# Widening the bf16 stationary operands of scores and maxima to 128 columns in a cross-attention kernel

## The chip, the cores and the metric

The kernel runs on one core of a Trainium2 chip. The metric is the device time of one execution in microseconds; lower is better. Times are medians of several executions, and the profile is one further execution recorded by the hardware profiler.

## What is computed

A layer of cross attention followed by a block of attention and experts, on `x` of 32 x 56 x 128 with a context of 32 x 1500 x 128. The change touches the cross attention alone, and of that the scores and their row maxima:

```python
q = jax.nn.relu(queries @ Wq + bq)           # queries = layernorm(x), 32 x 56 x 128
k = jax.nn.relu(keys @ Wk + bk)              # keys = values = context, 32 x 1500 x 128
v = jax.nn.relu(values @ Wv + bv)
q, k, v = (_split_heads(q), _split_heads(k), _split_heads(v))   # 16 heads of 8
scores = jnp.einsum('bhqd,bhkd->bhqk', q, k) / jnp.sqrt(jnp.float32(dk))
attn = jax.nn.softmax(scores, axis=-1)
y = jnp.einsum('bhqk,bhkd->bhqd', attn, v)
x = x + relu(y @ Wo + bo)                    # then the feed-forward block on layernorm(x)
```

## The kernel before

The 32 batches have 1500 keys each, cut into three chunks of 500 (`CH`), so that there are 96 chunks (`NCH`). Six chunks, two batches, make one pass of the loop body (`PERIOD`); each of the six steps is written out, first and last pass stand outside the loop. Step `k` works on the scores of chunk n, the maxima of chunk n + 4, the values of n + 5 and the keys of n + 6.

Queries and keys are cut into three bf16 parts each, and the six products that matter are stacked along the contraction: a pair of heads takes 96 rows (`ROWS`). `k_stack` holds the stacked keys: 128 partitions, six chunks, eight pairs of heads, 500 columns in bf16. SyncE fills rows 0 to 95 by six DMAs a chunk (line 257); rows 96 to 98 are ones, against which `q_turn` carries the negated maximum of each query in three parts, so that the exponent comes out with the maximum taken off.

The two kinds of matmul that the change touches:

- `scores` (line 666): for each of four tiles of 125 keys (`TK`) and each of the eight pairs, the stationary operand is 99 rows by 125 columns of `k_stack`, and 112 columns of `q_turn` move. So there are 32 weight loads and 32 matmuls a chunk, 3072 in all. Four pairs fill one bank `s_bank`, which ScalarE turns into `probs` by one exponential (line 373).
- `max_scores` (line 683): for each pair the stationary operand is 96 rows by 112 columns of `q_max` and the 500 columns of the chunk move. There are eight a chunk, 768 in all. VectorE takes the row maximum of each bank `m_bank` (line 443); there are two such banks, so that the maximum matmul of a pair waits until VectorE has read that of two pairs earlier (`max_read`).

Beside them TensorE runs `pv` (line 699, twelve fp32 matmuls a tile with stationaries of 25 and 17 columns, in column tiles of the array), `keys` (715), `values` (725), and once a batch `max_rows` (744, which brings the negated maxima into rows: bf16 stationaries of 3 columns, 112 columns moving), `y_turn` (759, 762), `y_back` (771) and `out_proj` (779). Every engine works in its own program order; the order of TensorE is written by hand:

```python
scores(i, k, 0); max_scores(i, k, 0); pv(previous chunk, 3); max_scores(i, k, 1)
scores(i, k, 1); out_proj(i, k); max_scores(i, k, 2); pv(i, k, 0); max_scores(i, k, 3)
keys(i, k); max_scores(i, k, 4); values(i, k); max_scores(i, k, 5)
scores(i, k, 2); y_turn(i, k); max_scores(i, k, 6); pv(i, k, 1); max_rows(i, k)
scores(i, k, 3); max_scores(i, k, 7); pv(i, k, 2); y_back(i, k)
```

VectorE's order beside the eight maxima: `parts_of_max` (lines 561 to 567) at the head of every third step, the end of the previous batch (`finish_a`, `finish_c` from line 486, statistics to line 516, `finish_b`), and `values` (526, 530) between maxima 4 and 5. In the start GpSimd writes zeros and ones (lines 309 to 322), VectorE cuts the queries (`cut`, lines 608 to 610), and slots 3 to 5 of `k_stack` serve as scratch space (`early`) until that is over.

Of the kernel before, what the change touches and what calls it, by code (L numbers as in the profile page):

```python
# [26 lines left out]
HP = H // 2  # L27
PQ = 2 * SQ
CH = 500
TK = 125  # L30
NT = CH // TK
CPB = SK // CH
NCH = B * CPB
# [54 lines left out]
def cross_attention(nc, ins, t):  # L88
# [8 lines left out]
    with ExitStack() as ctx:  # L97
        def sb(name, shape, dt=F32):
            return ctx.enter_context(nc.sbuf_tensor(name, shape, dt))
# [4 lines left out]
        def sem(name):  # L104
            return ctx.enter_context(nc.semaphore(name))
# [3 lines left out]
        k_res = sb("k_res", [D, CH])  # L109
        kp = sb("kp", [D, 3, 3, CH], BF16)  # L110
        probs = sb("probs", [128, 3, H * SQ])
        q_max = sb("q_max", [ROWS, 2, HP * PQ], BF16)
        max_part = sb("max_part", [PQ, 2, HP, CPB])
        neg_max = sb("neg_max", [PQ, HP])
        max_res = sb("max_res", [PQ, HP])
# [40 lines left out]
        ident = sem("ident_ready")  # L156
        ones_ready = sem("ones_ready")
        ones_spread = sem("ones_spread")
        var_done = sem("var_done")
        std_done = sem("std_done")  # L160
        xn_done = sem("xn_done")
# [64 lines left out]
        @block.sync  # L226
        def _(sp):
            def load_ctx(i, k):
                n = at(i, k)
                if there(n):  # L230
                    if isinstance(n, int):
                        src = ins["ctx"][n]
                    else:
                        src = ins["ctx"][bass.ds(sp.snap(n), 1)].rearrange("o d s -> (o d) s")
                    if isinstance(n, int) and n < 3:
                        return
                    wait(sp, vals_done, n - 2)
                    sp.dma_start(cT[:, k % 3, :], src).then_inc(ctx_loaded[k % 3], 16)

            def step(i, k):  # L240
                if isinstance(i, int) and i < 0 and k >= 2:
                    sp.wait_ge(q_zero, 3)
                    sp.wait_ge(q_ready, G)
                    sp.wait_ge(q_cut, G)
                    for j in range(3 * (k - 2), 3 * (k - 1)):
                        stack_q(j // 2, j % 2, slice(B_FIRST, B), q_rest_stacked)
                load_ctx(i, k + 6)
                n = at(i, k + 5)
                if isinstance(n, int) and 1 <= n < PERIOD:
                    sp.wait_ge(ones_ready, 1)  # L250
                    sp.dma_start(t.k_stack[SHIFT:DEEP, n, :, :], t.k_stack[SHIFT:DEEP, 0, :, :])\
                        .then_inc(ones_spread, 16)
                if there(n):
                    wait(sp, scores_done, 2 * NT * (n - 5))
                    sp.wait_ge(kcut_ready, n + 1)
                    for s in range(NSLOT):
                        sp.dma_start(t.k_stack[s:ROWS:NSLOT, (k + 5) % PERIOD, :, :],
                                     kp[:, (k + 5) % 3, K_PART[s], :]).then_inc(stack_loaded[(k + 5) % PERIOD], 16)


            x_rows = ins["x"].rearrange("(n par) q d -> par q n d", par=2)

            def load_x(pairs, done):
                for par in range(2):
                    sp.dma_start(t.x[64 * par:64 * par + SQ, pairs, :], x_rows[par][:, pairs, :]).then_inc(done, 16)
                    sp.dma_start(t.x[64 * par + SQ:64 * par + 64, pairs, :], x_rows[par][0:64 - SQ, pairs, :])\
                        .then_inc(done, 16)

            load_x(slice(0, 4), x_first)
            for dst, src in ((wq[:, :], ins["Wq"]), (bq[:, :], ins["bq"]), (t.wk[:, :], ins["Wk"]),  # L270
                             (t.bk[:, :], ins["bk"])):
                sp.dma_start(dst, src).then_inc(wqk_in, 16)
            load_x(slice(4, PAIRS), x_in)
            for n in range(3):
                sp.dma_start(cT[:, n, :], ins["ctx"][n]).then_inc(ctx_loaded[n], 16)
            for dst, src in ((t.wv[:, :], ins["Wv"]), (t.wo[:, :], ins["Wo"]),
                             (bv_col[:, :], ins["bv"].rearrange("a d -> d a")),
                             (t.neg_bv[:, :], ins["bv"].partition_broadcast(128)),
                             (bo_row[:, :], ins["bo"].partition_broadcast(128))):
                sp.dma_start(dst, src).then_inc(w_in, 16)  # L280
            sp.wait_ge(q_zero, 1)

            def stack_q(s, h2, batches, done):
                r = 8 * NSLOT * h2 + s
                sp.dma_start(t.q_stack[r:8 * NSLOT * (h2 + 1):NSLOT, :, h2, batches, :]
                             .rearrange("p g b q -> p g (b q)"),
                             qp[64 * h2:64 * h2 + 64, Q_PART[s], batches, :].rearrange("p b q -> p (b q)"))\
                    .then_inc(done, 16)

            sp.wait_ge(q_ready, 1)  # L290
            sp.wait_ge(q_cut, 1)
            for s in range(NSLOT):
                for h2 in range(2):
                    stack_q(s, h2, slice(0, B_FIRST), q_stacked)
            step(-1, 0)
            steps(sp, step)

            for dst, src in ((t.g1[:, :], ins["g1"]), (t.g2[:, :], ins["g2"]), (t.ff_wq[:, :], ins["fWq"]),
                             (t.wvc[:, :], ins["Wvc"]), (t.ff_wo[:, :], ins["fWo"]), (t.wr[:, :], ins["Wr"]),
                             (t.ebias[:, :], ins["eb"].partition_broadcast(128))):  # L300
                sp.dma_start(dst, src).then_inc(ff_in, 16)
            for h in range(FH):
                sp.dma_start(t.wkc[:, h, :], ins["Wkc"]).then_inc(ff_in, 16)
            sp.wait_ge(w_in, 16 * 5)
            sp.wait_ge(ff_in, 16 * 11)

        @block.gpsimd
        def _(g):
# [8 lines left out]

            g.memset(t.k_stack[SHIFT:DEEP, 0, :, :].bitcast(U32), TWO_ONES).then_inc(ones_ready, 1)
            g.wait_ge(ones_ready, 1)
            for c in range(2):  # L320
                z = t.q_stack[:, 4 * c:4 * c + 4, :, B_FIRST:B, :].rearrange("p g h b q -> p (g h) (b q)")
                g.memset(z.bitcast(U32), 0).then_inc(q_zero, 1)
                g.wait_ge(q_zero, 2 + c)

            def step(i, k):
# [18 lines left out]
                if k % 3 == 0 and there(b, B):  # L344
                    if isinstance(b, int) and b in (0, 2):
                        g.wait_ge(q_stacked if b == 0 else q_rest_stacked, 16 * 2 * NSLOT)
                    g.tensor_copy(grid(q_max[:, kb % 2, :]), q_rows(b)).then_inc(qmax_ready, 1)
                b, kb = 2 * i + k // 3 + 1, k // 3 + 1
                if k % 3 == 1 and there(b, B):
                    g.tensor_copy(grid(t.q_turn[0:ROWS, kb % 2, :]), q_rows(b)).then_inc(qturn_ready, 1)  # L350
# [1 line left out]
            def grid(a):  # L352
                return a.rearrange("p (g q) -> p g q", q=SQ)
# [84 lines left out]
        def _(v):  # L438
# [196 lines left out]
            v.tensor_tensor(t.const_row[:, :], ps[4][:, 0:D], bo_row[:, :], ALU.add).then_inc(row_ready, 1)  # L635
            for c in range(1, G):
                cut(c)

            step(-1, 0)
            steps(v, step)  # L640
# [8 lines left out]
        def _(pe):  # L649
            def scores(i, k, tile):  # L650

                n = at(i, k)
                if not there(n):
                    return
                if k % 3 == 0 and tile == 0:
                    b = 2 * i + k // 3
                    if isinstance(b, int) and b == 0:
                        pe.wait_ge(ones_spread, 16 * (PERIOD - 1))
                    pe.wait_ge(qturn_ready, b + 1)
                    pe.wait_ge(shift_ready, 2 * (b + 1))  # L660
                for half in range(2):
                    j = 2 * NT * k + 2 * tile + half
                    wait(pe, probs_ready, 2 * NT * n + 2 * tile + half - 2)
                    for p in range(4):
                        g = 4 * half + p
                        m = pe.matmul(s_bank[j % 3][0:TK, PQ * p:PQ * (p + 1)],  # L666
                                      t.k_stack[0:DEEP, k % PERIOD, g, TK * tile:TK * (tile + 1)],
                                      t.q_turn[0:DEEP, k // 3 % 2, PQ * g:PQ * (g + 1)], start=True, stop=True)
                    m.then_inc(scores_done, 1)

            def max_scores(i, k, pair):
# [3 lines left out]
                if pair == 0:  # L675
# [4 lines left out]
                    if kk % CPB == 0:  # L680
                        pe.wait_ge(qmax_ready, 2 * i + kk // CPB + 1)
                wait(pe, max_read, HP * n + pair - 1)
                pe.matmul(m_bank[pair % 2][0:PQ, 0:CH], q_max[:, kk // CPB % 2, PQ * pair:PQ * (pair + 1)],  # L683
                          t.k_stack[0:ROWS, kk % PERIOD, pair, :], start=True, stop=True).then_inc(maxs_done, 1)

            def pv(i, k, tile):

# [154 lines left out]
def program(nc, ins, out):  # L842
    with ExitStack() as ctx:
# [17 lines left out]
        with ExitStack() as attn:  # L861
# [7 lines left out]
            t.neg_bv = sa("neg_bv", [128, D])  # L869
            t.wo = sa("wo", [D, D])  # L870
            t.const_row = sa("const_row", [128, D])
            t.k_stack = sa("k_stack", [128, PERIOD, HP, CH], BF16)
            t.q_turn = sa("q_turn", [128, 2, HP * PQ], BF16)
            t.v_aug = sa("v_aug", [TK, PERIOD, NT, VW])
            t.q_stack = sa("q_stack", [ROWS, HP, 2, B, SQ], BF16)
# [624 lines left out]
```

## Time and profile before

| | |
|---|---|
| median of 3 executions | 1100.05 us (1098.34 to 1100.95) |
| the profiled execution | 1100.74 us |
| its span, first to last instruction | 1099.0 us |
| TensorE matmuls, busy | 1008.4 us, 92% |
| TensorE weight loads, busy (beside matmuls) | 687.9 us, 63% |
| VectorE, busy | 862.7 us, 78% |
| ScalarE, busy | 590.6 us, 54% |
| GpSimd, busy | 408.2 us, 37% |
| first to last scores matmul | 85.8 to 927.3 us |

Busy is the time in which an engine has at least one instruction under way. A matmul's record lasts longer than its turn in the array: the records of neighbours overlap, and what a matmul costs in a stream is the distance from its start to the next one's. Where a timeline merges a run of x alike, that distance is (length of the run less the length of one) / (x - 1). [...]

### The profile page before, as it was taken

Reading aid. Unit: us, or ns where it says so; the run is one execution under the profiler, and the core shown is the slowest. Engines: PE = TensorE matmul, PEld = TensorE weight load, DVE = VectorE, ACT = ScalarE, POOL = GpSimd, SP = SyncE. Lnnn points to the kernel's source line nnn. Section 1 sums busy time; section 2 is a strip of 40 time slices with the busy share of each in tenths; the row PEclk is TensorE's granted clock in tenths of the full one; section 3 lists DMA queues with packets and bytes.
Section 4 is the critical chain, followed back from the end, with each engine's and each line's share of the span. In section 5 each row is a group of like instructions: output and inputs, shape, how many; then the busy total and the mean of one; then the engine's idle time right before and its main releaser. Section 6 shows DMA issues by size and latency. Waiting matters only on the chain. (4 is left out here: it accounts for less than half of the span.)

```text
span 1099.0 us, 31857 instructions
## 1 busy us (share of the span) xinstructions
PE 1008.4 (92%) x11130; PEld 687.9 (63%) x11130; DVE 862.7 (78%) x2029; ACT 590.6 (54%) x1169; POOL 408.2 (37%) x377
## 2 busy tenths in 40 slices
PE   1569999999999999999999999999999998588998
PEld 0336666666666666666666666666666666375665
DVE  7657777888777787877777788778787771888998
ACT  1216666666666666666666666666666656353221
POOL 5334444444444444444444444444444420201000
PEclk9869999999999999999999999999999999799999
DMA  3464444444444444444444444444444420000001
GB/s 81 100 179 109 122 114 114 112 116 114 119 115 119 115 118 116 112 112 112 112 114 115 118 115 118 116 118 116 114 112 112 112 66 1 22 2 1 23 22 33
DMA packets 109371, 106.07 MB, mean 97 GB/s; under 512 B 14215, under 2 KB 108551, under 8 KB 109334
## 3 DMA queue, kind: packets, MB, share of 16 engines
q1 hardware_dynamic: 109334, 105.58, 36.6%
q8 instruction: 23, 0.38, 0.1%
q14 instruction: 14, 0.11, 0.0%
HBM read 28.01 MB, written 0.92 MB: 26 GB/s over the span
## 5 line engine op out<-in xcount | busy, mean ns | idle before, releaser
L443 DVE TENSOR_REDUCE max_part<-m_bank 112x1 f32<-112x500 f32 x768 | 506.5, 674 | 147.8 <-PE m_bank L683 138.7
L373 ACT ACTIVATE probs<-s_bank 125x448 f32<-125x448 f32 x768 | 375.4, 541 | 188.8 <-PE s_bank L666 186.5
L683 PE MATMUL m_bank<-k_stack,q_max 96*112 96x500 bf16 x768 | 304.0, 398 | 27.0 <-DVE max_part L443 22.5
L337 POOL TENSOR_TENSOR kp<-k,kp 128x500 bf16<-128x500 f32 x96 | 109.5, 1140 | 480.0 <-ACT kp L397 400.4
L699 PE MATMUL y_sum<-probs,v_aug 125*25 125x168 f32 (+1 forms) x4608 | 256.8, 298 | 0.2 <-ACT probs L373 0.2
L666 PEld LDWEIGHTS s_bank<-q_turn,k_stack 99*125 99x125 bf16 x3072 | 226.7, 139 | 44.6 <-issue 21.4
L666 PE MATMUL s_bank<-q_turn,k_stack 99*125 99x112 bf16 x3072 | 247.8, 224 | 1.1 <-ACT q_turn L405 0.6
L699 PEld LDWEIGHTS y_sum<-probs,v_aug 125*25 125x25 f32 (+1 forms) x4608 | 136.6, 101 | 105.6 <-issue 65.3
L683 PEld LDWEIGHTS m_bank<-k_stack,q_max 96*112 96x112 bf16 x768 | 99.9, 130 | 108.4 <-issue 51.1
L393 ACT ACTIVATE k<-bank_b,bk 128x500 f32<-128x500 f32 x96 | 65.0, 677 | 167.0 <-PE bank_b L715 167.0
L725 PEld LDWEIGHTS bank_a<-wv,cT 128*125 128x125 f32 x768 | 101.9, 192 | 28.1 <-issue 24.2
L341 POOL TENSOR_TENSOR kp<-k_res,kp 128x500 bf16<-128x500 f32 x96 | 109.4, 1140 | 7.5
L338 POOL TENSOR_TENSOR k_res<-k,kp 128x500 f32<-128x500 f32 x96 | 109.1, 1137 | 0.0
L715 PE MATMUL bank_b<-cT,wk 128*128 128x500 f32 x192 | 101.0, 608 | 5.1 <-DMA cT<-in_ctx 5.1
L725 PE MATMUL bank_a<-wv,cT 128*125 128x128 f32 x768 | 102.1, 277 | 0.0
L526 DVE TENSOR_TENSOR v_aug<-bank_a,neg_bv 125x384 f32<-125x384 f32 x96 | 53.4, 557 | 20.8 <-PE bank_a L725 20.5
L397 ACT ACTIVATE kp<-bank_b,bk 128x500 bf16<-128x500 f32 x96 | 64.3, 670 | 0.0
L1290 ACT ACTIVATE th<-ff_bank 128x448 f32<-128x448 f32 x36 | 19.3, 542 | 61.4 <-PE ff_bank L1407 61.4
L1415 PEld LDWEIGHTS ff_bank<-w,hid 128*128 128x128 f32 x288 | 37.9, 194 | 18.0 <-issue 17.6
L715 PEld LDWEIGHTS bank_b<-cT,wk 128*128 128x128 f32 x192 | 37.7, 198 | 9.1 <-DMA cT<-in_ctx 6.0
L1415 PE MATMUL ff_bank<-w,hid 128*128 128x128 f32 x288 | 38.6, 278 | 3.8 <-DVE x L1187 3.8
L1187 DVE SCALAR_TENSOR_TENSOR x<-ff_bank,comb_e,x 128x128 f32<-128x128 f32 x144 | 40.1, 341 | 0.4 <-PE ff_bank L1415 0.3
(172 smaller groups left out, 807.1 us busy)
## 6 DMA issues: line engine op xcount, KB each, us to landing
k_stack<-kp SPq DMA_DIRECT2D x576, 125.0 KB, 2.4
cT<-in_ctx SPq DMA_DIRECT2D x96, 250.0 KB, 2.8
q_stack<-qp SPq DMA_DIRECT2D x12, 210.0 KB
w<-in_W SPq DMA_DIRECT2D x27, 64.0 KB, 1.9
out<-x SPq DMA_DIRECT2D x8, 112.0 KB
x<-in_x SPq DMA_DIRECT2D x2, 336.0 KB
x<-in_x SPq DMA_DIRECT2D x2, 112.0 KB
q_stack<-qp SPq DMA_DIRECT2D x12, 14.0 KB
```

The lines of the kernel that those rows point to most:

```text
L337: g.tensor_tensor(kp[:, k % 3, 1, :], k32[:, k % 2, :], kp[:, k % 3, 0, :], ALU.subtract)
L338: g.tensor_tensor(k_res[:, :], k32[:, k % 2, :], kp[:, k % 3, 0, :], ALU.subtract)\
L341: g.tensor_tensor(kp[:, k % 3, 2, :], k_res[:, :], kp[:, k % 3, 1, :], ALU.subtract)\
L373: a.activation(probs[0:TK, (NT * k + tile) % 3, HALF * half:HALF * (half + 1)], s_bank[j % 3][0:TK, 0:HALF], ACT.Exp, scale=SCALE).then_in ...
L393: a.activation(k32[:, k % 2, :], bank_b[:, 0:CH], ACT.Relu, bias=t.bk[:, 0:1])
L443: v.tensor_reduce(max_part[:, kk // CPB % 2, pair, kk % CPB:kk % CPB + 1], m_bank[pair % 2][0:PQ, 0:CH], AX_X, ALU.max).then_inc(max_read, 1)
L666: m = pe.matmul(s_bank[j % 3][0:TK, PQ * p:PQ * (p + 1)], t.k_stack[0:DEEP, k % PERIOD, g, TK * tile:TK * (tile + 1)], t.q_turn[0:DEEP, k ...
L683: pe.matmul(m_bank[pair % 2][0:PQ, 0:CH], q_max[:, kk // CPB % 2, PQ * pair:PQ * (pair + 1)], t.k_stack[0:ROWS, kk % PERIOD, pair, :], sta ...
L699: m = pe.matmul(y_bank[32 * col_tile:32 * col_tile + wd, col:col + SQ * cnt], t.v_aug[:, k % PERIOD, tile, vcol:vcol + wd], probs[0:TK, (N ...
L715: pe.matmul(bank_b[:, 0:CH], t.wk[:, :], cT[:, k % 3, :], start=True, stop=True).then_inc(keys_done, 1)
L725: m = pe.matmul(bank_a[0:TK, D * tile:D * (tile + 1)], cT[:, kk % 3, TK * tile:TK * (tile + 1)], t.wv[:, :], start=True, stop=True)
L1415: m = pe.matmul(down_bank[k % 2][:, D * n:D * n + D], hid[:, k % 3, 2 * n:2 * n + 2, :].rearrange("p n q -> p (n q)"), w2[:, k // G, :], s ...
```

## The change

Every stationary operand of `scores` and `max_scores` becomes 128 columns wide. A scores tile takes three columns more than its 125 keys: for tiles 0 to 2 these are the first keys of the next tile, for the last tile they are columns 500 to 502 of a row that is now 504 long (`KC`), whose four spare columns VectorE sets to zero once in the start. A maximum takes 16 columns more than its 112 queries: the next pair's, or for the last pair 16 zero columns that GpSimd writes once. The results have 128 rows in place of 125 and 112; ScalarE and VectorE read the same rows as before. The moving operands keep their 112 and 500 columns, and the counts of matmuls, exponentials, maxima and DMAs stay. The rows of `k_stack` that the DMAs write start 1008 bytes apart, not 1000; each piece is 1000 bytes as before. In the diff, left-out context is not marked.

```diff
@@ constants, tiles, semaphores
+KC = 504
+FULL = 128
-        q_max = sb("q_max", [ROWS, 2, HP * PQ], BF16)
+        q_max = sb("q_max", [ROWS, 2, HP * PQ + FULL - PQ], BF16)
+        pad_zero = sem("pad_zero")
-            t.k_stack = sa("k_stack", [128, PERIOD, HP, CH], BF16)
+            t.k_stack = sa("k_stack", [128, PERIOD, HP, KC], BF16)
@@ SyncE
-                        sp.dma_start(t.k_stack[s:ROWS:NSLOT, (k + 5) % PERIOD, :, :],
+                        sp.dma_start(t.k_stack[s:ROWS:NSLOT, (k + 5) % PERIOD, :, 0:CH],
                                      kp[:, (k + 5) % 3, K_PART[s], :]).then_inc(stack_loaded[(k + 5) % PERIOD], 16)
@@ GpSimd, start
             g.wait_ge(ones_ready, 1)
+            g.memset(q_max[:, :, HP * PQ:HP * PQ + FULL - PQ], 0.0).then_inc(pool, 1)
+            g.wait_ge(pool, 2)
@@ GpSimd, step
-                    g.tensor_copy(grid(q_max[:, kb % 2, :]), q_rows(b)).then_inc(qmax_ready, 1)
+                    g.tensor_copy(grid(q_max[:, kb % 2, 0:HP * PQ]), q_rows(b)).then_inc(qmax_ready, 1)
@@ VectorE, start
             for c in range(1, G):
                 cut(c)
+            v.wait_ge(q_cut, G)
+            v.memset(t.k_stack[0:ROWS, :, :, CH:KC], 0.0).then_inc(pad_zero, 1)
@@ TensorE, scores
                         pe.wait_ge(ones_spread, 16 * (PERIOD - 1))
+                        pe.wait_ge(pad_zero, 1)
-                        m = pe.matmul(s_bank[j % 3][0:TK, PQ * p:PQ * (p + 1)],
-                                      t.k_stack[0:DEEP, k % PERIOD, g, TK * tile:TK * (tile + 1)],
+                        m = pe.matmul(s_bank[j % 3][0:FULL, PQ * p:PQ * (p + 1)],
+                                      t.k_stack[0:DEEP, k % PERIOD, g, TK * tile:TK * tile + FULL],
                                       t.q_turn[0:DEEP, k // 3 % 2, PQ * g:PQ * (g + 1)], start=True, stop=True)
@@ TensorE, max_scores
-                pe.matmul(m_bank[pair % 2][0:PQ, 0:CH], q_max[:, kk // CPB % 2, PQ * pair:PQ * (pair + 1)],
-                          t.k_stack[0:ROWS, kk % PERIOD, pair, :], start=True, stop=True).then_inc(maxs_done, 1)
+                pe.matmul(m_bank[pair % 2][0:FULL, 0:CH], q_max[:, kk // CPB % 2, PQ * pair:PQ * pair + FULL],
+                          t.k_stack[0:ROWS, kk % PERIOD, pair, 0:CH], start=True, stop=True).then_inc(maxs_done, 1)
```

## Rows read from the trace of the kernel before

**Rows 1.** The page: span, then busy time, share and instructions of each engine.

```profile
span 1099.0 us, 31857 instructions
...
PE 1008.4 (92%) x11130; PEld 687.9 (63%) x11130; DVE 862.7 (78%) x2029; ACT 590.6 (54%) x1169; POOL 408.2 (37%) x377
```

**Rows 2.** The page, 40 slices of the span: busy tenths of TensorE, granted clock.

```profile
PE   1569999999999999999999999999999998588998
...
PEclk9869999999999999999999999999999999799999
```

**Rows 3.** Waits, 93.2 to 897 us: waiter, releaser, total us, times, longest.

```profile
ACT probs L373 <- PE s_bank L666: 175.0, 302, 2.0
...
DVE max_part L443 <- PE m_bank L683: 120.6, 289, 0.9
```

**Rows 4.** Groups by line, 93.2 to 897 us, TensorE: busy, mean ns, idle.

```profile
L683 PE MATMUL m_bank<-k_stack,q_max 96*112 96x500 bf16 x722 | 283.4, 393 | 12.0 <-DVE max_part L443 12.0
...
L666 PE MATMUL s_bank<-q_turn,k_stack 99*125 99x112 bf16 x2888 | 231.0, 223 | 0.0
L725 PE MATMUL bank_a<-wv,cT 128*125 128x128 f32 x720 | 93.4, 272 | 0.0
...
L744 PE MATMUL bank_b<-ident_b,max_cut 112*3 112x112 bf16 x120 | 10.8, 213 | 0.0
```

**Rows 5.** Timeline of TensorE's matmuls, 500 to 512 us: start, us, line, count.

```profile
499.88 1.04 PE L725 MATMUL bank_a<-wv,cT 128*125 128x128 f32 x8
...
500.97 0.62 PE L666 MATMUL s_bank<-q_turn,k_stack 99*125 99x112 bf16 x8
501.43 0.38 PE L683 MATMUL m_bank<-k_stack,q_max 96*112 96x500 bf16 x1
...
502.33 0.67 PE L666 MATMUL s_bank<-q_turn,k_stack 99*125 99x112 bf16 x8
...
506.20 0.42 PE L683 MATMUL m_bank<-k_stack,q_max 96*112 96x500 bf16 x1 [0.18 <-DVE max_part L443]
506.55 0.67 PE L699 MATMUL y_sum<-probs,v_aug 125*25 125x168 f32 x12
507.15 0.42 PE L683 MATMUL m_bank<-k_stack,q_max 96*112 96x500 bf16 x1
...
510.83 0.36 PE L744 MATMUL bank_b<-ident_b,max_cut 112*3 112x112 bf16 x4
```

**Rows 6.** Groups by line and shape, weight loads, whole span: busy, mean ns.

```profile
L666 PEld LDWEIGHTS s_bank<-q_turn,k_stack 99*125 99x125 bf16 x3072 | 226.7, 139 | 44.6 <-issue 21.4 <-ACT probs L373 5.8
...
L683 PEld LDWEIGHTS m_bank<-k_stack,q_max 96*112 96x112 bf16 x768 | 99.9, 130 | 108.4 <-issue 51.1 <-DVE max_part L443 49.2 <-DMA k_stack<-kp 3.2
...
L715 PEld LDWEIGHTS bank_b<-cT,wk 128*128 128x128 f32 x192 | 37.7, 198 | 9.1 <-DMA cT<-in_ctx 6.0 <-issue 1.2
...
L744 PEld LDWEIGHTS bank_a<-ident_b,max_cut 112*3 112x3 bf16 x128 | 8.5, 84 | 0.9 <-issue 0.9
...
L771 PEld LDWEIGHTS bank_b<-ident,yn 128*128 128x128 f32 x32 | 4.4, 139 | 6.8 <-issue 5.7 <-DVE yn L474 1.1
```

**Rows 7.** Waits of TensorE in one pass of the loop body, 478 to 531.6 us.

```profile
PE m_bank L683 <- DVE max_part L443: 0.8, 2, 0.7
```

**Rows 8.** Timeline of VectorE around the first of these waits, 502.3 to 506.8 us.

```profile
503.25 0.68 DVE L443 TENSOR_REDUCE max_part<-m_bank 112x1 f32<-112x500 f32 x1 [0.22 <-PE m_bank L683]
...
504.77 0.79 DVE L567 TENSOR_TENSOR max_cut<-max_res,max_cut 112x8 bf16<-112x8 f32 x1
505.48 1.85 DVE L443 TENSOR_REDUCE max_part<-m_bank 112x1 f32<-112x500 f32 x3
```

**Rows 9.** Timeline of VectorE around the second, 523.6 to 531.5 us.

```profile
524.20 0.29 DVE L486 TENSOR_TENSOR o_tmp<-bank_b,const_row 56x128 f32<-56x128 f32 x1
...
528.03 0.87 DVE L516 COPY mv<-mv_new 56x2 f32 x1
...
529.59 1.86 DVE L443 TENSOR_REDUCE max_part<-m_bank 112x1 f32<-112x500 f32 x3
```

**Rows 10.** Timeline of TensorE beside it, 523.6 to 531.5 us.

```profile
529.00 0.67 PE L666 MATMUL s_bank<-q_turn,k_stack 99*125 99x112 bf16 x8
530.31 0.42 PE L683 MATMUL m_bank<-k_stack,q_max 96*112 96x500 bf16 x1 [0.65 <-DVE max_part L443]
```

**Rows 11.** Timeline of VectorE in the start, 22 to 62 us.

```profile
41.28 1.43 DVE L610 TENSOR_TENSOR qp<-k_stack,qp 128x448 bf16<-128x448 f32 x1
42.64 0.55 DVE L526 TENSOR_TENSOR v_aug<-bank_a,neg_bv 125x384 f32<-125x384 f32 x1
43.10 0.28 DVE L530 TENSOR_TENSOR v_aug<-bank_a,neg_bv 125x128 f32<-125x128 f32 x1
```

**Rows 12.** Timeline of GpSimd in the start, 0 to 60 us.

```profile
0.74 0.20 POOL L309 MEMSET ident<- 128x128 f32 x1 [0.29 <-POOLq L1491]
...
25.92 1.13 POOL L337 TENSOR_TENSOR kp<-k,kp 128x500 bf16<-128x500 f32 x1 [10.22 <-ACT kp L397]
```

**Rows 13.** Timeline of TensorE in the start, 30 to 90 us.

```profile
44.02 1.25 PE L683 MATMUL m_bank<-k_stack,q_max 96*112 96x500 bf16 x2 [3.58 <-DVE max_part L443]
...
53.81 1.08 PE L683 MATMUL m_bank<-k_stack,q_max 96*112 96x500 bf16 x2 [2.91 <-DMA k_stack<-kp]
...
59.38 2.03 PE L715 MATMUL bank_b<-cT,wk 128*128 128x500 f32 x2 [2.88 <-DMA cT<-in_ctx]
```

## The prediction

> **What bounds the kernel now.** I read the page first: TensorE's matmuls are busy for 92% of the span and its weight loads for 63%, beside VectorE at 78% and ScalarE at 54% [rows 1]. The slices put that into place: from the fourth of 40 to the 33rd TensorE is at nine tenths or more, with the full clock granted [rows 2]; only the start and the change to the feed-forward block dip. Then the waits of that stretch, 93.2 to 897 us, which is 15 passes of the loop body: ScalarE waits 175.0 us for scores and VectorE 120.6 us for maxima, both on TensorE [rows 3], while TensorE's matmuls wait only 12.0 us, all of it for VectorE to free a bank of maxima [rows 4]. So TensorE's own stream sets the pace of the 96 chunks, and a nanosecond taken from it there is a nanosecond off the end, except where VectorE holds it up.
>
> A busy TensorE may still be stretched by its loads, so the timeline comes next. Eight scores matmuls take 0.62 us from the first start to the last end; with 223 ns for one [rows 4] that is (620 - 223) / 7 = 57 ns from start to start [rows 5]. The max_rows matmuls move the same 112 columns in bf16, but load 3 columns: (360 - 213) / 3 = 49 ns [rows 4, 5]. The same stream of columns thus runs 8 ns faster behind a short load: a scores step is bound by its load of 125 columns, not by what moves. The loads themselves are recorded at 139 ns for 125 columns, 130 for 112 and 84 for 3 [rows 6], that is (139 - 84) / 122 = 0.45 ns a column on a fixed 84 ns.
>
> **The change, part by part.** What decides is the time of a bf16 load of 128 columns, and no row has one. The rows give two ends. Going on at 0.45 ns a column it is 140 ns, a little worse than now. At the other end it hides behind the moving columns, as the 3-column loads do, and the step is 49 ns. Width alone does not settle a load's time in this trace: 128 fp32 columns take 198 ns at line 715 and 139 ns at line 771 [rows 6], so there are ways of loading that differ by half. I take the short end as the likeliest.
>
> The Trainium skill ("TensorE: Matmul & The Clock Gate", section Weight-path perf modes) says that weights which are not fp32 are loaded several at a time when there are exactly 128 of them, and calls the gain about twofold; no run here shows it. By that rule half of 125 columns at 0.45 ns, an estimate of 28 ns, lies below the 49 ns of the stream, and the step would be 49 ns: the end that I take.
>
> At that end a chunk saves:
> - inside the four scores runs 28 steps at 57 - 49 = 8 ns: 224 ns;
> - four maxima that follow a scores run, one such step each: 32 ns;
> - the first load of the runs that follow pv (tiles 0 and 3) lies open: such a run takes 0.67 us, not 0.62 [rows 5], so 50 ns; between nothing and all of it can go, I take half: 2 x 25 = 50 ns;
> - the maxima behind pv (pairs 1 and 3) likewise, 0.42 against 0.38 us [rows 5]: 2 x 20 = 40 ns.
>
> Together 346 ns (ends 256 and 436), and 96 x 346 = 33.2 us (24.6 to 41.9).
>
> What VectorE takes back: in each pass TensorE waits twice at a maximum, 0.8 us together [rows 7]. Ahead of the first wait (506.20 [rows 5]) VectorE is late from 503.25 on, held by parts_of_max with its step of 0.79 us, and runs three maxima without a pause [rows 8]. Ahead of the second (530.31, 0.65 us [rows 10]) it is late from 524.20 on: end of batch, a copy of 0.87 us, values, three maxima [rows 9]. What TensorE saves inside these stretches it waits away. In the first lie two scores runs (56 ns each, one open load 25), a maximum behind a run (8) and one behind pv (20): 165 ns; in the second the same. That is 0.33 us a pass, 15 passes: 5.0 us. Elsewhere VectorE has room, 120.6 us of waiting [rows 3] against some 30 us that TensorE gains; should as much again be lost at new waits, it is 10 us.
>
> The last four chunks have no maxima, and ScalarE comes closer there: 1 us less.
>
> The additions are in the start. VectorE's zeroing of the spare columns stands, with a wait on its own last cut, between the rows at 41.28 and 42.64 [rows 11], and its first maxima are what TensorE waits for at 44.02 [rows 13]. The nearest row is the 0.28 us of line 530; with the wait at most 0.5 us. Behind it TensorE waits 2.91 and 2.88 us for DMAs [rows 13] that come from keys and not from VectorE, which can cover it whole; I take 0.2. GpSimd's zeroing of 32 columns (0.20 us for 128 in line 309) has 10.22 us of idle behind it [rows 12]: nothing, and 0.2 us if that cover were gone. SyncE issues the same DMAs in pieces of 1000 bytes; TensorE's new wait stands ahead of the first scores at 85.8 us, some 40 us after that zeroing. The wider results cost nothing, since the 112 and 500 columns that move are what a step takes, and the readers read the same rows.
>
> Sum: 33.2 - 5.0 - 1 - 0.2 = 27.0 us. Against the profiled execution, 1100.74 us (1.7 above its span), that is 1073.7; the median before is 0.7 us lower, so 1073 us. The ends, 41.9 - 2.5 - 1 at best and 24.6 - 10 - 1.5 at worst, give 1062 to 1087.
>
> **The rivals.** *The load is no shorter*: the change does not do what its width can be for. Then three columns at 0.45 ns lengthen every scores step by 1.4 ns, 3072 x 1.4 = 4.2 us, and 16 columns lengthen a maximum by 7.2 ns where its load counts, at most six of eight a chunk: 4.1 us. Of 8.3 us the sixth part that lies in VectorE's two stretches is hidden: 3.5 to 6.9 us slower, 1105. It decides as soon as 128 columns take longer than 125. For it speaks the straight line through the three bf16 widths in [rows 6]; against it only that no row has the full width.
>
> *Half of the loads*: tiles 1 and 3 start at columns 125 and 375, an odd number of bf16 elements, and could load at the old rate. Tile 0 and 2 runs and all maxima then gain 56 + 56 + 25 + 32 + 40 = 209 ns, less 16 x 1.4 = 22: 187 ns a chunk, 18.0 us; less half of the losses, 15 us: 1085. No row shows an odd start paying more or less (the runs at 500.97 and 502.33 differ by the open load alone).
>
> *A wide load disturbs the stream*, so that a pair gets a longer floor. The nearest row is the fp32 pair of line 725, eight in 1.04 us, (1040 - 272) / 7 = 110 ns [rows 4, 5]: at most 53 ns x 3072 = 163 us slower, 1263. Against it: in the rows so far the step follows the longer of load and stream, with some 6 ns between. The Trainium skill (same page, section Back-to-back issue gap) gives about 81 ns for a sustained pair of load and 128 columns; by it the sum would be 24 x 3072 = 74 us slower, 1174. The 57 ns of this trace, with 125 columns loaded and 112 moved, already contradict it.
>
> *VectorE becomes the bound and takes nearly all*: it would need its 120.6 us of waiting to vanish, four times what is gained; then about 1099.
>
> **How the numbers follow.** Short load 0.62 (1073), half 0.12 (1085), no shorter 0.17 (1105), disturbed 0.03, eaten up 0.06. Faster by over 0.2% (2.2 us, about what a measurement of this kernel can tell from no change) takes the first two and a little of the eaten one: 0.75; same 0.05; slower 0.20. The likeliest case's own range is 1062 to 1087; with the half case that holds some 0.7, so the range goes on to the unshortened load: 1062 to 1107.
>
> **What would show it.** The scores load well under 139 ns and runs of eight at 7 x 49 + 213, about 0.56 us; open runs nearer to 0.6 than to 0.67; loads at 140 ns and runs of 0.63 show the first rival; runs of two lengths by tile the second. TensorE's waits for VectorE should grow from 0.8 to about 1.1 us a pass; many new ones would show the loss under-counted. What makes me wrong is the one unpriced thing, the load of full width.

## The result, and the profile after

The changed kernel takes 1070.56 us (median of 1069.79 to 1071.5), the kernel before 1099.87 in the same comparison: a ratio of 0.9735 with a 95% interval of 0.9718 to 0.9752, 29 us faster. The prediction was 1073, with 1062 to 1087 for its likeliest case and 1062 to 1107 as its range. The profiled execution took 1071.14 us, its span is 1068.1.

The rows that answer to [rows 1], from the page of the changed kernel: busy time, share and instructions of each engine.

```profile
span 1068.1 us, 31860 instructions
...
PE 967.6 (91%) x11130; PEld 625.3 (59%) x11130; DVE 860.5 (81%) x2030; ACT 587.5 (55%) x1169; POOL 408.8 (38%) x378
```

The counts are those of before but for the new zeroings. TensorE is 41 us less busy with matmuls, its loads 63 us less; the busy times of the others change by 3 us at most.

The loads, whole span, grouped by line and shape, changed kernel (lines 674 and 691 are the scores and maxima that were 666 and 683), answer to [rows 6]:

```profile
L674 PEld LDWEIGHTS s_bank<-q_turn,k_stack 99*128 99x128 bf16 x3072 | 177.9, 99 | 53.6 <-issue 22.0 <-ACT probs L378 5.5
...
L691 PEld LDWEIGHTS m_bank<-k_stack,q_max 96*128 96x128 bf16 x768 | 74.4, 97 | 121.6 <-DVE max_part L448 57.8 <-issue 57.1 <-DMA k_stack<-kp 3.7
```

More columns, and a shorter load: 139 to 99 ns and 130 to 97. Over the 84 ns of a 3-column load that leaves 15 ns, where the 125 columns took 55. The answer for the scores line alone gives the spread (minimum / median / maximum in ns):

```profile
L674 PEld LDWEIGHTS s_bank<-q_turn,k_stack x3072: 94/98/157, 85.7 to 896.5; 99*128 99x128 bf16 x192
L674 PE MATMUL s_bank<-q_turn,k_stack x3072: 209/213/301, 85.7 to 896.5; 99*128 99x112 bf16 x192
```

If tiles 1 and 3, which start at an odd element, loaded slowly, half of the loads would stand near 139 ns, and the mean of all would be near 119, not 99. The matmuls are recorded at 213 ns, as those of max_rows were [rows 4].

TensorE's timeline, changed kernel, from 481 to 492.5 us, answers to [rows 5]:

```profile
486.47 0.38 PE L691 MATMUL m_bank<-k_stack,q_max 96*128 96x500 bf16 x1
486.69 0.56 PE L674 MATMUL s_bank<-q_turn,k_stack 99*128 99x112 bf16 x8
487.08 0.38 PE L691 MATMUL m_bank<-k_stack,q_max 96*128 96x500 bf16 x1
487.39 0.67 PE L707 MATMUL y_sum<-probs,v_aug 125*25 125x168 f32 x12
487.98 0.57 PE L674 MATMUL s_bank<-q_turn,k_stack 99*128 99x112 bf16 x8
...
490.00 0.66 PE L707 MATMUL y_sum<-probs,v_aug 125*25 125x168 f32 x12
490.60 0.38 PE L691 MATMUL m_bank<-k_stack,q_max 96*128 96x500 bf16 x1
490.82 0.56 PE L674 MATMUL s_bank<-q_turn,k_stack 99*128 99x112 bf16 x8
491.92 0.38 PE L691 MATMUL m_bank<-k_stack,q_max 96*128 96x500 bf16 x1 [0.54 <-DVE max_part L448]
```

A hidden run is down from 0.62 to 0.56 us: (560 - 213) / 7 = 50 ns a step, the stream's own pace. A run behind pv (487.98) takes 0.57, where it took 0.67: the open load, 50 ns before, is now 10. A maximum behind pv (490.60) is down from 0.42 to 0.38.

The last row is the other side: at 491.92 TensorE stands idle for VectorE for 0.54 us, where it was 0.18 us [rows 5]. The waits of one pass, 464.7 to 516.5 us, answer to [rows 7]; they were 0.8 us:

```profile
PE m_bank L691 <- DVE max_part L448: 1.3, 2, 0.7
```

The second place of the pass, VectorE and TensorE of the changed kernel from 508.5 to 516.5 us, answers to [rows 9] and [rows 10]:

```profile
509.16 0.29 DVE L491 TENSOR_TENSOR o_tmp<-bank_b,const_row 56x128 f32<-56x128 f32 x1
...
512.99 0.80 DVE L521 COPY mv<-mv_new 56x2 f32 x1
...
514.47 1.84 DVE L448 TENSOR_REDUCE max_part<-m_bank 112x1 f32<-112x500 f32 x3
```

```profile
512.33 0.56 PE L674 MATMUL s_bank<-q_turn,k_stack 99*128 99x112 bf16 x8
513.01 0.38 PE L691 MATMUL m_bank<-k_stack,q_max 96*128 96x500 bf16 x1
513.33 0.67 PE L707 MATMUL y_sum<-probs,v_aug 125*25 125x168 f32 x12
513.92 0.57 PE L674 MATMUL s_bank<-q_turn,k_stack 99*128 99x112 bf16 x8
515.20 0.38 PE L691 MATMUL m_bank<-k_stack,q_max 96*128 96x500 bf16 x1 [0.71 <-DVE max_part L448]
```

The wait at 515.20 has its like one pass earlier, so a pass takes 515.20 - 463.46 = 51.74 us; before it took 53.59:

```profile
463.46 0.38 PE L691 MATMUL m_bank<-k_stack,q_max 96*128 96x500 bf16 x1 [0.71 <-DVE max_part L448]
```

The difference is 1.85 us a pass, and 15 passes make 27.7 us of the 29. Below, the length of a pass is the mean of 13, from the start of the first maximum of chunk 12 to that of chunk 90.

### The profile page after: what moved, and what is told of

Read it like the earlier page. It is cut to its first block and busy times, and to the rows that moved or that the text cites. A ratio compares the mean times of both kernels' runs of the same rounds, so it can differ in the third digit from the quotient of the medians.

```text
span 1068.1 us, 31860 instructions
## 1 busy us (share of the span) xinstructions
PE 967.6 (91%) x11130; PEld 625.3 (59%) x11130; DVE 860.5 (81%) x2030; ACT 587.5 (55%) x1169; POOL 408.8 (38%) x378
## 5 line engine op out<-in xcount | busy, mean ns | idle before, releaser
L691 PE MATMUL m_bank<-k_stack,q_max 96*128 96x500 bf16 x768 | 293.4, 384 | 36.4 <-DVE max_part L448 29.1
L674 PE MATMUL s_bank<-q_turn,k_stack 99*128 99x112 bf16 x3072 | 217.6, 213 | 1.4 <-ACT probs L378 0.8
L674 PEld LDWEIGHTS s_bank<-q_turn,k_stack 99*128 99x128 bf16 x3072 | 177.9, 99 | 53.6 <-issue 22.0
L691 PEld LDWEIGHTS m_bank<-k_stack,q_max 96*128 96x128 bf16 x768 | 74.4, 97 | 121.6 <-DVE max_part L448 57.8
```

Of the source, the lines that this page charges most:

```text
L674: m = pe.matmul(s_bank[j % 3][0:FULL, PQ * p:PQ * (p + 1)], t.k_stack[0:DEEP, k % PERIOD, g, TK * tile:TK * tile + FULL], t.q_turn[0:DEEP, ...
L691: pe.matmul(m_bank[pair % 2][0:FULL, 0:CH], q_max[:, kk // CPB % 2, PQ * pair:PQ * pair + FULL], t.k_stack[0:ROWS, kk % PERIOD, pair, 0:CH ...
```

## The experiments

**Is it the width of exactly 128?** Both kinds of stationary at 127 columns, all else as changed:

```diff
-                        m = pe.matmul(s_bank[j % 3][0:FULL, PQ * p:PQ * (p + 1)],
-                                      t.k_stack[0:DEEP, k % PERIOD, g, TK * tile:TK * tile + FULL],
+                        m = pe.matmul(s_bank[j % 3][0:127, PQ * p:PQ * (p + 1)],
+                                      t.k_stack[0:DEEP, k % PERIOD, g, TK * tile:TK * tile + 127],
...
-                pe.matmul(m_bank[pair % 2][0:FULL, 0:CH], q_max[:, kk // CPB % 2, PQ * pair:PQ * pair + FULL],
+                pe.matmul(m_bank[pair % 2][0:127, 0:CH], q_max[:, kk // CPB % 2, PQ * pair:PQ * pair + 127],
```

> Everything of the change stays, but both kinds of stationary are 127 columns wide, not 128. Theory (the load is short at exactly 128 columns, below that it costs 0.45 ns a column): loads of scores at 140 ns, runs of eight at 0.63 us; two columns more than before on 3072 loads (2.8 us) and fifteen on up to 576 maxima (3.9 us), a sixth of it hidden: 1102 to 1106 us. Rival (any wider load, the longer rows or the fuller array help as such): about 1071 us, loads near 99 ns.

Measured: 1108.06 us, 1.0072 times before (1.0036 to 1.0107). The loads, whole span, by line and shape:

```profile
L674 PEld LDWEIGHTS s_bank<-q_turn,k_stack 99*127 99x127 bf16 x3072 | 228.4, 139 | 43.9 <-issue 21.4 <-ACT probs L378 5.4
L691 PEld LDWEIGHTS m_bank<-k_stack,q_max 96*127 96x127 bf16 x768 | 105.6, 138 | 107.7 <-issue 52.5 <-DVE max_part L448 47.3 <-DMA k_stack<-kp 3.4
```

One column fewer than 128 and the load is back at 139 ns, and the kernel is slower than before. The rival is out. A pass takes 53.92 us, 0.33 more than before: 15 passes make 5 us, inside the 2 to 6 expected. The whole came out 2 us above what was expected. In the profiled execution the first scores matmul starts 1.8 us later than before (87.6 against 85.8), and the clock in the start was granted less: windows of the kernel with 127 columns, then of the kernel before (busy time of TensorE, its loads, VectorE, ScalarE, GpSimd; then the granted clock):

```profile
60.00:90.00 30.00, 21.46 (x77) 12.29 (x77) 17.31 (x33) 7.22 (x12) 11.79 (x11) 0.67 0.53 137
90.00:120.00 30.00, 29.88 (x319) 19.99 (x318) 20.73 (x38) 17.01 (x34) 11.87 (x11) 0.90 0.42 112
```

```profile
60.00:90.00 30.00, 21.15 (x93) 11.84 (x92) 18.87 (x35) 7.82 (x13) 11.82 (x11) 0.78 0.56 147
90.00:120.00 30.00, 29.81 (x363) 20.74 (x362) 23.49 (x49) 19.59 (x38) 15.21 (x15) 1.00 0.46 121
```

A late start needs no wide maxima: with the scores alone widened (below) the start has maxima of 112 columns, and the first scores matmul comes at 87.9. That the clock makes the start late is not shown: the kernel of the next experiment was granted 0.68 between 60 and 90 us and starts its scores at 85.8.

**What do the additions cost?** Longer rows, zeroings and the new wait kept, the loads narrow again:

```diff
-                        m = pe.matmul(s_bank[j % 3][0:FULL, PQ * p:PQ * (p + 1)],
-                                      t.k_stack[0:DEEP, k % PERIOD, g, TK * tile:TK * tile + FULL],
+                        m = pe.matmul(s_bank[j % 3][0:125, PQ * p:PQ * (p + 1)],
+                                      t.k_stack[0:DEEP, k % PERIOD, g, TK * tile:TK * tile + 125],
...
-                pe.matmul(m_bank[pair % 2][0:FULL, 0:CH], q_max[:, kk // CPB % 2, PQ * pair:PQ * pair + FULL],
+                pe.matmul(m_bank[pair % 2][0:112, 0:CH], q_max[:, kk // CPB % 2, PQ * pair:PQ * pair + 112],
```

> The longer rows, both zeroings and the new wait stay, the stationaries go back to 125 and 112 columns. Theory (the gain is in the loads, the additions lie in the start and are mostly covered): 1099.9 to 1100.4 us, loads at 139 and 130 ns. Rival (the 1008-byte pitch of the rows is what helps, through loads or DMA writes): up to 29 us faster than before, loads shorter than 139 ns.

Measured: 1099.96 us, ratio 0.9994 (0.9972 to 1.0016); loads of 138 and 130 ns, a pass of 53.59 us. The pitch of the rows does nothing that can be measured by itself, and the additions cost nothing that can be measured. In the profile of the changed kernel they are covered: VectorE's zeroing takes 0.14 us, and the two maxima that waited for VectorE until 44.02 [rows 13] wait until 44.35; but the first scores matmul starts at 85.7 us, before it was 85.8.

**Which of the two loads carries the gain?** First the scores stay at 128 columns and the maxima go back:

```diff
-                pe.matmul(m_bank[pair % 2][0:FULL, 0:CH], q_max[:, kk // CPB % 2, PQ * pair:PQ * pair + FULL],
+                pe.matmul(m_bank[pair % 2][0:112, 0:CH], q_max[:, kk // CPB % 2, PQ * pair:PQ * pair + 112],
```

> Scores at 128 columns, maxima back at 112. Theory: the steps inside the runs (28 x 8 ns) and the open first loads (2 x 40 ns by the profile after) are kept, 304 of 396 ns a chunk; what VectorE takes back shrinks too: 22 to 25 us faster than before, 1075 to 1078 us; scores loads 99 ns, maxima loads 130. Rival (the short load of a maximum, whose bank VectorE waits for, carries more than its count): over 1082 us.

Measured: 1080.54 us, ratio 0.9795 (0.976 to 0.9831), 22.5 us off 1100; a pass of 52.33 us, 1.26 less than before.

Then the maxima stay and the scores go back:

```diff
-                                      t.k_stack[0:DEEP, k % PERIOD, g, TK * tile:TK * tile + FULL],
+                                      t.k_stack[0:DEEP, k % PERIOD, g, TK * tile:TK * tile + 125],
```

> Maxima at 128 columns, scores back at 125. Theory: four steps behind a scores run (8 ns) and two open loads (30 ns) a chunk, 92 ns, 8.8 us before VectorE takes a part: 5 to 9 us faster than before, 1091 to 1095 us, and the gains of this and of the scores alone add up to the whole 29 us within 3. Rival (as above): over 12 us faster alone.

Measured: 1093.57 us, ratio 0.9915 (0.9883 to 0.9947), 9 us; a pass of 53.04 us, 0.55 less. By passes, 1.26 + 0.55 = 1.81 of the 1.85 us of both: the gains add up. The maxima give 0.55 / 6 = 92 ns a chunk, the 92 that were counted from the profile after. The scores give 1.26 / 6 = 210 ns of 304; what VectorE takes back comes mostly out of theirs: counted from the last start, as in the next section, TensorE's maxima come 1.80 us a pass late with the scores alone, 1.38 with the maxima alone and 1.32 before. By the ratio the scores alone lie inside the 22 to 25 us expected; their median lies 2.5 us above the expected 1078, and in the profile the late start (87.9 against 85.8) makes 2.1 of these.

**What does VectorE take back?** The order of VectorE is spread, with the same instructions and the same result. First in the kernel before and in the changed one alike:

```diff
-                parts_of_max(i, k)
                 pair_max(i, k, 0)
+                parts_of_max(i, k, 0)
                 finish_a(i, k)
                 pair_max(i, k, 1)
+                parts_of_max(i, k, 1)
                 finish_c(i, k)
                 pair_max(i, k, 2)
-                statistics_a(i, k)
+                parts_of_max(i, k, 2)
+                finish_d(i, k)
                 pair_max(i, k, 3)
-                statistics_b(i, k)
                 pair_max(i, k, 4)
-                statistics_c(i, k)
                 values(i, k)
                 pair_max(i, k, 5)
                 finish_b(i, k)
+                statistics_a(i, k)
                 pair_max(i, k, 6)
+                statistics_b(i, k)
                 pair_max(i, k, 7)
+                statistics_c(i, k)
```

Here parts_of_max is cut at its two waits on itself, and finish_d is what came in finish_c after the sum with the constant row.

> The changed kernel, with VectorE's order spread: parts_of_max in three pieces behind the maxima 0, 1 and 2, the rest of the batch's end behind maximum 2, its statistics behind maxima 5, 6 and 7. Same instructions, same result. Theory (what TensorE still loses is its wait for VectorE in two places of each pass, 1.3 us): most of 15 x 1.3 = 19 us goes, 1053 to 1062 us; at least 1.0 of the 1.3 us a pass is gone from the waits. Rival (VectorE is late by the sum of its work, and the order only moves the waits): 1068 to 1072 us, with waits at other maxima.

> The kernel before, with the same spread order of VectorE. Theory: the 0.8 us a pass of before go, 15 x 0.8 = 12 us, 1087 to 1092 us; and the widening is worth more between the two spread kernels than between the two others, 33 to 38 us instead of 29, because nothing of it is waited away. Rival (the widening's gain was never lost to VectorE): 29 us between the spread kernels as well.

Measured: the changed kernel with the spread order 1042.11 us, ratio to before 0.9457 (0.9412 to 0.9503); the kernel before with it 1079.05 us, 0.98 (0.9755 to 0.9846). TensorE's maxima between 200 and 800 us (busy, mean ns, idle before) in the spread changed kernel, the spread kernel before, and the changed kernel as it was:

```profile
L708 PE MATMUL m_bank<-k_stack,q_max 96*128 96x500 bf16 x577 | 218.7, 379 | 0.0
```

```profile
L700 PE MATMUL m_bank<-k_stack,q_max 96*112 96x500 bf16 x552 | 215.5, 390 | 0.0
```

```profile
L691 PE MATMUL m_bank<-k_stack,q_max 96*128 96x500 bf16 x556 | 210.9, 379 | 16.0 <-DVE max_part L448 14.5
```

The waits are gone in both, and none came up elsewhere, so the rival falls. But the new order did more than move work: with the same instructions VectorE is busy for 838.0 us instead of 860.5 (841.8 instead of 862.7 in the kernel before). The changed kernel as it was shows where this comes from, VectorE between 488 and 494 us and GpSimd between 489 and 492:

```profile
489.91 0.48 DVE L569 TENSOR_TENSOR max_cut<-neg_max,max_cut 112x8 bf16<-112x8 f32 x1
...
490.49 0.79 DVE L572 TENSOR_TENSOR max_cut<-max_res,max_cut 112x8 bf16<-112x8 f32 x1
```

```profile
489.22 1.14 POOL L346 TENSOR_TENSOR kp<-k_res,kp 128x500 bf16<-128x500 f32 x1
490.30 0.95 POOL L355 COPY q_turn<-q_stack 96x896 bf16 x1
```

The same two steps of parts_of_max can take 0.17 us each (the shortest of their 32 records). Here the first ends at 490.39 and the second at 491.28, each just behind the end of a GpSimd instruction (490.36 and 491.25). The copy of 0.80 us at 512.99 in the other stretch, 0.15 at its shortest, ends at 513.79, and a GpSimd instruction at 513.77. In all 47 cases where one of these three instructions takes more than 0.25 us, it starts inside a GpSimd instruction and ends 23 to 32 ns after that one's end, and no shorter record of the three lies wholly inside one. In the spread kernel 15 long ones are left, all of the copy. So how much of the gain comes from the order itself, and how much from falling outside GpSimd's instructions, is not shown: no run moved GpSimd's work.

Both gains are larger than expected, 28 us against some 19 and 21 against 12; why, stands in the next section. And the widening is worth 37 us between the spread kernels, not 29: its whole value, with nothing waited away. The spread changed kernel is the fastest of all.

**Do the two late stretches of VectorE stand alone?** Each half of the new order by itself, in the changed kernel. Only parts_of_max spread (finish_d stands right behind finish_c, the statistics in their old places):

```diff
-                parts_of_max(i, k)
                 pair_max(i, k, 0)
+                parts_of_max(i, k, 0)
                 finish_a(i, k)
                 pair_max(i, k, 1)
+                parts_of_max(i, k, 1)
                 finish_c(i, k)
+                finish_d(i, k)
                 pair_max(i, k, 2)
+                parts_of_max(i, k, 2)
                 statistics_a(i, k)
```

> The changed kernel with parts_of_max alone spread behind the maxima 0, 1 and 2; the end of the batch as in the changed kernel. Theory (each of the two late stretches of VectorE costs its own wait, and a wait seen as idle time of TensorE is short by the some 0.2 us by which the record of the matmul before it outlasts its turn): this stretch shows 0.54 us and costs about 0.75, 15 x 0.75 = 11 us off 1070.6, 1057 to 1062 us; the wait of 0.7 us at the last maximum of the other stretch stays. Rival (the stretches hang together, one relieved moves the wait to the other): 1067 to 1072 us.

And only the end of the batch spread, parts_of_max whole at the head of its step:

```diff
                 pair_max(i, k, 2)
-                statistics_a(i, k)
+                finish_d(i, k)
                 pair_max(i, k, 3)
-                statistics_b(i, k)
                 pair_max(i, k, 4)
-                statistics_c(i, k)
                 values(i, k)
                 pair_max(i, k, 5)
                 finish_b(i, k)
+                statistics_a(i, k)
                 pair_max(i, k, 6)
+                statistics_b(i, k)
                 pair_max(i, k, 7)
+                statistics_c(i, k)
```

> The changed kernel with the end of the batch and its statistics spread alone; parts_of_max at the head of its step as in the changed kernel. Theory: the other stretch shows 0.71 us and costs about 1.1 (both its waits, each short by 0.2), 15 x 1.1 = 17 us off 1070.6, 1051 to 1058 us; the gains of this and of the parts alone add up to those of both, 28.5 us, within 3. Rival (as above): 1067 to 1072 us.

Measured: the parts alone 1058.84 us (ratio 0.9612, 0.9565 to 0.9658), as the theory had it; the end of the batch alone 1074.1 us (0.9747, 0.9694 to 0.98), no gain but a small loss (a pass of 51.95 us, 0.21 more than the changed kernel's), against 1051 to 1058 expected. TensorE's waits between 200 and 800 us, the parts alone and then the end alone:

```profile
PE m_bank L708 <- DVE max_part L448: 8.5, 12, 0.7
```

```profile
PE m_bank L708 <- DVE max_part L448: 20.3, 23, 0.9
```

And the place to which the second one went, VectorE of the kernel with only the end spread, from 490 to 500 us:

```profile
494.23 0.68 DVE L448 TENSOR_REDUCE max_part<-m_bank 112x1 f32<-112x500 f32 x1
494.83 0.47 DVE L530 COPY mv<-mv_new 56x2 f32 x1
495.22 0.17 DVE L579 TENSOR_REDUCE max_cut<-max_part 112x8 bf16<-112x24 f32 x1
...
495.50 0.68 DVE L583 TENSOR_TENSOR max_cut<-neg_max,max_cut 112x8 bf16<-112x8 f32 x1
...
496.40 1.85 DVE L448 TENSOR_REDUCE max_part<-m_bank 112x1 f32<-112x500 f32 x3
```

The statistics, moved to the end of their step, run straight into parts_of_max at the head of the next, and VectorE reaches the three maxima later still: TensorE waits at pair 2 of that step instead:

```profile
497.13 0.39 PE L708 MATMUL m_bank<-k_stack,q_max 96*128 96x500 bf16 x1 [0.82 <-DVE max_part L448]
```

Here my theory of two separate stretches fell and the rival held: VectorE's lateness is carried from one step into the next. Alone the two halves give 11.7 us and a loss of 3.5, together 28.5: moving the end of the batch later helped only where parts_of_max was spread too. With the parts alone spread VectorE is busy for 841.1 us, with the end alone for 857.7 (860.5 as it was), so the half that gained is also the one that takes steps out of GpSimd's instructions; with the end alone the step at 495.50 still takes 0.68 us.

## Why the prediction was right

**The load of full width** was the one unpriced thing, and the end that I took holds: 99 ns, a step of 50 ns, hidden behind the stream. The straight line through 3, 112 and 125 columns, which spoke for the first rival, holds to 127 (139 ns) and breaks at 128. The Trainium skill ("TensorE: Matmul & The Clock Gate", section Weight-path perf modes) names that condition, 128 weights that are not fp32, and the trace agrees; it calls the measured gain about twofold, where here the part that grows with the columns fell from 55 to 15 ns.

**Half of the loads**: wrong, by the mean of 99 ns over all four tiles, two of which start at odd elements.

**A wide load disturbs the stream**: wrong, by the step of 50 ns. The Trainium skill ("TensorE: Matmul & The Clock Gate", section Back-to-back issue gap) gives 81 ns a pair for 128 columns moved; with 112 moved the trace does not agree, at 50 ns now and 57 before.

**The terms of the sum.** The 28 steps of 8 ns and the four maxima behind a run were sized right (224 and 32 ns): the merged rows, which are rounded, give a step of 57 and then 50 ns, the starts of single matmuls (the runs at 500.97 before and at 490.82 after) 57.1 and 49.4. The open loads were taken at half and go almost whole: 40 of 50 ns for a run and 30 to 40 of 40 for a maximum, so that a chunk saves some 396 ns in place of 346. The two spread kernels, without waits, differ by 52.15 - 49.91 = 2.24 us a pass, 373 ns a chunk: between the two.

**What VectorE takes back** was under-counted, 0.33 us a pass; measured, 2.24 - 1.85 = 0.39. The two errors partly cancel, which is luck: 1.75 us a pass expected, 1.85 found. The steps of 0.79 and 0.87 us that I read as VectorE's own work are long beside GpSimd's instructions in the kernel before too: they end at 505.56 and 528.90, GpSimd's at 505.53 and 528.87. Behind it lies a larger error of reading. I took TensorE's waits of before as 0.8 us a pass [rows 7], yet the spread order gives back 53.59 - 52.15 = 1.44 us. An idle time in the profile begins when the record of the last matmul ends, and that record outlasts its turn. In the changed kernel the run at 513.92 has its last start at 513.92 + 0.57 - 0.21 = 514.28, and a next matmul could have started 50 ns later; the maximum came at 515.20, 0.87 us late, where the row says 0.71. At 491.92 it is 0.70 and not 0.54. The maximum at 513.01 has no wait in its row at all and is 0.28 us late, by the run at 512.33. Together 1.85 us a pass, against 1.83 that the spread order recovers (51.74 - 49.91).

**The tail** gave more than I took in these two profiles. From the first to the last start of scores it is 30.7 us less (841.5 to 810.8), of which 27.7 lie in the 15 passes and 3.0 in the rest, where I had about 1. But that needs no wide loads: the kernel with the additions and narrow loads, whose pass is that of before, takes 838.5 us there, 3.0 less than before. What differs in these profiles is the clock of the last chunks. Windows there, before, after, and with narrow loads and the additions (the sixth number behind the comma is the granted clock):

```profile
902.50:905.50 3.00, 3.00 (x33) 1.76 (x30) 1.72 (x4) 1.25 (x3) 0.00 (x0) 0.54 0.01 3
905.50:909.50 4.00, 4.00 (x42) 2.86 (x40) 0.59 (x5) 1.96 (x4) 0.00 (x0) 0.50 0.02 4
```

```profile
874.50:877.50 3.00, 3.00 (x33) 1.62 (x32) 1.76 (x4) 1.24 (x3) 0.00 (x0) 0.52 0.00 0
877.50:881.50 4.00, 4.00 (x76) 2.92 (x73) 0.60 (x5) 3.02 (x7) 0.00 (x0) 0.94 0.02 6
```

```profile
902.50:905.50 3.00, 3.00 (x53) 2.11 (x53) 2.36 (x8) 1.90 (x5) 0.00 (x0) 1.00 0.01 3
905.50:909.50 4.00, 4.00 (x76) 3.06 (x70) 0.00 (x0) 3.52 (x8) 0.00 (x0) 1.00 0.02 4
```

In all three, TensorE waits for VectorE in the last maxima. Before it ran at 1.2 GHz right after for 7 us, after for some 3.4, with narrow loads and the additions not at all; what decides it is open.

**The rival of VectorE** was right in kind and wrong in size: it takes a sixth of the gain, not all.

## What to carry to other kernels

Where a run of small matmuls is paced by its weight loads, compare its step with that of a run that moves the same columns behind a tiny stationary; the difference is what a faster load can give. Here a bf16 stationary padded to exactly 128 columns gave it, for the price of a few spare columns, and 127 gave nothing. Then look at the engine that frees the banks: judge a wait from the last start in the stream, not from the end of the last record, and spread that engine's side work between its regular pieces. Where one of its instructions takes several times its shortest record, look which other engine's instruction ends just before it.

## What the runs showed of the hardware

- A bf16 load of 128 columns is recorded at 97 to 100 ns (means of the runs), of 127 at 138 to 139, of 125 at 138 to 139, of 3 at 84; the short load comes with 99 and with 96 rows, and with starts at odd elements.
- Behind such a load the open first matmul of a run costs 10 ns more than a hidden one; behind 125 columns it cost 50.
- A wait that the profile shows as 0.54, 0.71 or not at all was 0.70, 0.87 and 0.28 us of TensorE's time.
- Three VectorE instructions take 0.15 to 0.17 us at their shortest, and up to 0.89 us when they start inside a GpSimd instruction; the long ones end 23 to 32 ns after it (47 of 47 cases over 0.25 us in the changed kernel). That GpSimd causes it was not tried.
